# Graph attention over gathered edges: the index loads move from SyncE's queue to ScalarE's

**Profiler page.** One profiled execution on the slowest core, in us unless ns is written; L12 is line 12 of the kernel. 1 busy time (PEld: TensorE's weight loads), 2 busy tenths in 40 slices (PEclk: granted clock), 3 DMA queues, 4 the chain that ended last, 5 costly groups with the idle time before them and its releaser, 6 DMA issues. The chain is left out here.

```text
span 5461.2 us, 88133 instructions
## 1 busy us (share of the span) xinstructions
PE 4079.9 (75%) x26117; PEld 2170.9 (40%) x26117; DVE 1764.6 (32%) x4373; ACT 1363.6 (25%) x3251; POOL 1926.1 (35%) x2075
## 2 busy tenths in 40 slices
PE   6677777777777777777777777777776877787778
PEld 3333333333333333333333333333333544454445
DVE  5222222222222222222222222222223454545444
ACT  2122222222222222222222222222222332233223
POOL 2244444444444444444444444444442000000000
PEclk9777777777777777777777777777777777788778
DMA  5566666666666666666666666666665000000000
GB/s 191 153 168 168 166 171 165 168 165 168 169 172 164 168 167 174 169 166 168 170 172 164 174 163 172 166 172 166 169 168 158 14 14 20 14 14 20 14 14 7
DMA packets 875308, 729.32 MB, mean 134 GB/s; under 512 B 645283, under 2 KB 738916, under 8 KB 875252
## 3 DMA queue, kind: packets, MB, share of 16 engines
q0 software_dynamic: 159520, 523.41, 32.4%
q1 hardware_dynamic: 715732, 205.36, 17.6%
HBM read 696.10 MB, written 32.23 MB: 133 GB/s over the span
## 5 line engine op out<-in xcount | busy, mean ns | idle before, releaser
L604 POOL DMA_INDIRECT F<-kv_rows,srci x1970 | 1882.0, 955 | 2148.4 <-DMA srci<-in_src 1473.6
L818 PE MATMUL ring<-ident,F 128*128 128x128 f32 x3940 | 829.2, 334 | 745.0 <-ACT FT L758 673.2
L758 ACT ACTIVATE FT<-ring 128x512 f32<-128x512 f32 (+1 forms) x1182 | 582.6, 527 | 2995.5 <-remote 2058.6
L818 PEld LDWEIGHTS ring<-ident,F 128*128 128x128 f32 x3940 | 496.3, 164 | 1246.1 <-ACT FT L758 825.9
L850 PE MATMUL pZ<-F,PT 128*32 128x192 f32 x9408 | 805.2, 391 | 98.2 <-issue 97.2
L662 DVE COPY PT<-pPT 128x384 f32<-128x384 f32 x393 | 219.2, 558 | 1610.1 <-PE pPT L840 1221.3
L656 DVE TENSOR_REDUCE nmx<-pS 128x1 f32<-128x384 f32 x393 | 219.1, 558 | 1017.1 <-remote 534.6
L850 PEld LDWEIGHTS pZ<-F,PT 128*32 128x32 f32 x9408 | 283.7, 126 | 491.3 <-issue 449.7
L831 PE MATMUL pS<-FT,qh 128*32 128x320 f32 x3144 | 437.5, 643 | 14.6 <-issue 12.0
L834 PE MATMUL pS<-F,G 80*32 80x320 f32 x3144 | 415.3, 612 | 0.0
L1082 POOL DMA_DIRECT2D out_dram<-accb x6 | 5.7, 958 | 1072.6 <-DVEq L1247 1072.6
(11 more groups left out here) (196 smaller groups left out, 3828.8 us busy)
## 6 DMA issues: line engine op xcount, KB each, us to landing
F<-in_edge_attrT SPq DMA_DIRECT2D x788, 80.0 KB
F<-in_edge_attr SPq DMA_DIRECT2D x788, 64.0 KB
F<-kv_rows,srci POOLq DMA_INDIRECT x1970
F<-in_dst SPq DMA_DIRECT2D x788, 20.0 KB
srci<-in_src SPq DMA_DIRECT2D x790, 1.0 KB
srci<-in_src SPq DMA_DIRECT2D x790, 0.2 KB
F<-in_edge_attr SPq DMA_DIRECT2D x788, 16.0 KB
kv_rows<-kvs SPq DMA_DIRECT2D x7, 1792.0 KB, 6.4
```

The costliest lines, as they stand in the source:

```text
L604: pool.indirect_dma_start(out=F[s][:, t, 0:KV], out_offset=None, in_=kv_d, in_offset=bass.IndirectOffsetOnAxis(ap=srci[j % GB][:, t:t + 1] ...
L758: act.activation(FT[j % 2][:, :, t0 * P:t1 * P], ring[n % 2][:, 0:KD * w].rearrange("p (k e) -> p k e", e=w), ACT.Copy).then_inc(ring_empt ...
L818: m = pe.transpose(ring[n % 2][:, k * w + (t - t0) * P:k * w + (t - t0 + 1) * P], F[j][:, t, k * 3 * BLK:k * 3 * BLK + P], ident[:, :])
```

**Timings so far.**

| | before |
|---|---|
| median of runs | 5458.64 us |
| profiled execution, its time | 5462.82 us |
| its span | 5461.2 us |
| mean granted clock of TensorE | 0.779 |
| PE busy | 4079.9 us (75%) |
| POOL busy | 1926.1 us (35%) |
| ACT busy | 1363.6 us (25%) |
| PE busy, tenths in 40 slices | 6677777777777777777777777777776877787778 |
| POOL busy, tenths in 40 slices | 2244444444444444444444444444442000000000 |

**Task.**

```python
src, dst = (edge_index[0], edge_index[1])
q = (x @ Wq.T + bq).reshape(n, HEADS, C)
k = (x @ Wk.T + bk).reshape(n, HEADS, C)
v = (x @ Wv.T + bv).reshape(n, HEADS, C)
e = (edge_attr @ We.T).reshape(-1, HEADS, C)
alpha = jnp.sum(q[dst] * (k[src] + e), axis=-1) / np.sqrt(C)
amax = jax.ops.segment_max(alpha, dst, num_segments=n)
ex = jnp.exp(alpha - amax[dst])
denom = jax.ops.segment_sum(ex, dst, num_segments=n)
alpha = ex / (denom[dst] + 1e-16)
out = jax.ops.segment_sum((v[src] + e) * alpha[..., None], dst, num_segments=n)
```

**Change tried.** The four index loads of group j + 3 are issued by ScalarE, right behind its eviction of `Zs` for group j, instead of by SyncE behind the edge loads of group j + 2. ScalarE reads the start offsets it needs from the table `offs` at every fourth group, for four groups at a time; SyncE reads those of the edge loads alone. The loads ahead of the loop stay on SyncE.

```diff
+                def load_indices(eng, oa, ob, j):
+
+                    s, done = srci[j % GB], idx_landed[j % GB]
+                    eng.dma_start(s[:, 0:TO], a["src"][bass.ds(oa, TO * P)].rearrange("(t p) -> p t", p=P)).then_inc(done, 16)
+                    eng.dma_start(s[0:HP, TO:TO + 1], src_t[bass.ds(oa, HP)].rearrange("(p t) -> p t", t=1)).then_inc(done, 16)
+                    eng.dma_start(s[HP:P, TO:TO + 1], a["src"][bass.ds(ob, HP)].rearrange("(p t) -> p t", t=1)).then_inc(done, 16)
+                    eng.dma_start(s[:, TO + 1:T], src_b[bass.ds(ob, TO * P)].rearrange("(t p) -> p t", p=P)).then_inc(done, 16)
...
                     @block.sync
...
                                     if j % HB == 0:
-                                        at = starts(b * (2 * GB) + 2 * (j + 2), 2 * (HB + 1))
+                                        at = starts(mybir.EngineType.SP, b * (2 * GB) + 2 * (j + 2), 2 * HB)
...
                                     load_edges(at[k], at[k + 1], j + 2)
-                                    load_indices(at[k + 2], at[k + 3], j + 3)
...
-                            sp.wait_ge(idx_landed[2], done * IDX + IDX)
-                            sp.sem_inc(load_turns, 1)
...
                     @block.scalar
...
+                            act.wait_ge(pass_ready, ps + 1)
+                            act.sem_inc(index_turns, 1)
                             with act.Fori(0, NB) as b:
...
                                 for j in range(GB):
+                                    if j % HB == 0:
+                                        at = starts(mybir.EngineType.Activation, b * (2 * GB) + 2 * (j + 3), 2 * HB)
                                     for q in range(len(PAIRS)):
...
                                     act.activation(Zs[:, :], pZ[:, 0:ZW], ACT.Copy).then_inc(z_out, 1)
+                                    k = 2 * (j % HB)
+                                    load_indices(act, at[k], at[k + 1], j + 3)
...
+                            done = act.snap(ps * NB + NB)
+                            act.wait_ge(idx_landed[2], done * IDX + IDX)
+                            act.sem_inc(index_turns, 1)
```

More of the change, by code:

```diff
@@ L502, in build @@
                 slot_free = sem("slot_free")
-                load_turns, gather_turns = sem("load_turns"), sem("gather_turns")
+                load_turns, gather_turns, index_turns = sem("load_turns"), sem("gather_turns"), sem("index_turns")
                 neq_done, pass_ready = sem("neq_done"), sem("pass_ready")
@@ L521, in blocks_done, with starts @@
                     return eng.snap(((longest + (OW - 1)) // OW) * NB)
+                src_t, src_b = a["src"][TO * P:], a["src"][HP:]
+                def load_indices(eng, oa, ob, j):
[4 more added lines that the diff above has]
+                    eng.dma_start(s[:, TO + 1:T], src_b[bass.ds(ob, TO * P)].rearrange("(t p) -> p t", p=P)).then_inc(done, 16)
+                def starts(engine, first, n):
+                    _, at = nc.values_load_multi_w_load_instructions(
+                        offs[0:1, bass.ds(first, n)], engines=[engine], min_val=0, max_val=E,
+                        skip_runtime_bounds_check_because="clamped to E by the vector engine")
+                    return at
                 with nc.Block() as block:
@@ L525, in _ @@
                     def _(sp):
[L526 to L535, removed]
+                        dst_t, ea_t, ea_b = a["dst"], a["edge_attr"][TO * P:, :], a["edge_attr"][HP:, :]
                         def load_edges(oa, ob, j):
@@ L554, in load_q @@
                             sp.dma_start(qb[half][:, :, :], q_v[:, :, bass.ds(first, HP)]).then_inc(qb_landed[half], 16)
[L556 to L562, removed]
+                        at = starts(mybir.EngineType.SP, 0, 6)
                         for j in range(2):
-                            load_indices(at[2 * j], at[2 * j + 1], j)
+                            load_indices(sp, at[2 * j], at[2 * j + 1], j)
                         for i in range(2):
@@ L569, in _ @@
                             load_edges(at[2 * j], at[2 * j + 1], j)
-                        load_indices(at[4], at[5], 2)
+                        load_indices(sp, at[4], at[5], 2)
                         longest, loop = long_loop(sp)
```

**Predicted.** The prediction took SyncE's queue, through late gathered rows, to bound the group loop at 10.2 us a group; 1.7 us less for 392 groups, about 670 us, gave 4790 us, range 4480 to 5200.

**After the run.** The kernel now needs 58.6% more time.

The changed kernel takes 8645.81 us (median; 8640.75 to 8648.52) against 5454.84 us of the kernel before, timed beside it (5442.86 to 5458.69): a ratio of 1.5856, 95% interval 1.5839 to 1.5874. It is slower by 3191 us.

The account below looks back on a forecast made before the run.

Parts of the forecast that it names:

- SyncE's queue holds back the kernel before: Loop over groups: SyncE's queue, occupied for 94% of the window, issues twelve transfers a group, 9.87 us a round.
- the late arrival of gathered rows: Loop over groups: gathered rows' arrival sets the time; GpSimd idles 1243.4 us of 3500 us until indices land.
- taking four issues off SyncE frees it: SyncE's queue: four of twelve issues a group go, at some 0.8 us a transfer.
- The remaining issues: SyncE's queue: eight issues at 0.8 us make 6.4 us, with occasional q loads about 6.7 us a group.
- the issues fit into ScalarE's idle time: ScalarE behind its Zs eviction: about 3.2 us of issues per group fit into some 8.4 us of idle time.
- the strongest way to the other side: ScalarE: four issues taking 9.5 us delay each group's first eviction about 1.1 us, giving 5890 us; slower overall 0.08.
- no longer queue behind eight edge loads and land well before the next turn: Index loads in the group loop: freed from SyncE's edge loads, they land well before GpSimd's next gathers; no separate size.
- The gain that the move could bring: Loop over groups: 8.4 to 8.5 us a group, 1.7 us less for 392 groups, about 670 us.

**Why the prediction was wrong.**

The prediction said 4790 us, a gain; the kernel took 8645.81 us, where it had taken 5454.84 us.

The main cause: the change didn't only move the index loads to another queue, it moved their trigger by two groups. On SyncE they were issued when the products of group j - 2 were done (the counter of free slots starts at four and rises by one with each group done, and SyncE waits for j + 3); behind ScalarE's last eviction they are issued when the products of group j are done. The rows that they fetch, of group j + 3, are transposed by TensorE in the round of group j + 1, the very next one. So index loads, gathers, landing, transposes and products follow one another in a closed chain of 18.11 us (5.02 us from the first issue to the first gather, 4.99 us to the fifth, 3.70 us until its rows release TensorE, 4.40 us to the next issue), where a round was 10.10 us. The mean round after is 18.24 us, and the 8.14 us more, times 392 groups, are the 3191 us lost. Two runs show it from both sides: with the loads left on ScalarE but for group j + 5 the kernel took 5172.51 us, 0.94 of the time before; with the loads left on SyncE but held back until the products of group j were done it took 8411.49 us (one run).

Point by point:

- That SyncE's queue holds back the kernel before is borne out: occupied for 94% of the stretch from 500 to 4000 us, it issued twelve transfers a group; when the index loads were given a longer lead on that same queue, its last waits vanished, its edge loads came late, and the time rose by 0.9% to 5544.82 us. That the late arrival of gathered rows is the way by which it does so isn't shown: in that stretch of the kernel before, TensorE's largest wait is for ScalarE's evictions (598.0 us in 272 times), and the profile lists none for gathered rows.
- That taking four issues off SyncE frees it was right: its waits for slots rose from 199.6 us in 3500 us to 4182.1 us in 6000 us. The remaining issues, put at about 6.7 us a round, occupied it for 5.5 us ((6000 - 4182.1) / 329); with the loads left on ScalarE but for group j + 5, where rounds overlap again, it was 7.3 us (rounds of 9.34 us, less 730.8 us of waits in 363 of them). The Trainium skill says, on the page "DMA: Bandwidth & Descriptors", section "Issuing engines are not separate DMA queues", that loads issued from several engines run on the same 16 DMA engines, so that only the time of issuing is saved, usually small beside the transfer. For a single load the trace agrees: ScalarE takes 0.39 to 0.66 us to issue one, and it lands after 2.2 to 2.3 us (medians). For the round it isn't small, since the issues add up: the run with the loads for group j + 5 restores the distance that the kernel before had, and it took 5172.51 us against 5496.10 us of the kernel before beside it, 324 us less.
- That the issues fit into ScalarE's idle time was right: the four take 2.54 us in one round of the trace (3007.45 to 3009.99 us), where 3.2 us had been put down, and the strongest way to the other side, issues that hold ScalarE for 9.5 us, didn't occur. The kernel is slower by another way than the one named.
- That the indices "no longer queue behind eight edge loads and land well before the next turn" is the step that failed. They land no sooner after their issue, with GpSimd starting 3.07 us after the last of the four issues in one round of the trace, 2.87 us in one of before. And the next turn of the gathers isn't a fixed 10 us away: TensorE stands waiting for that very gather. The prediction saw ScalarE's 8.41 us of idle time before its first eviction as room for the issues; once the loads were put behind the last eviction, that idle time became the wait for their own result (14.49 us before the first eviction in one round). The program order, which was there to read, says so: the wait in front of the loads and the round in which their rows are used.
- The gain that the move could bring was over-sized too. With the distance restored (5172.51 us) the round is 9.34 us, not 8.4 to 8.5. TensorE's own work doesn't fill it: TensorE is busy for 2629.67 of the 3390 us from 500 to 3890 us. The gathers then wait for slots that its products free, 1025.3 us in that stretch. What holds these products back is open; the last section has what the trace shows of it.

**What to carry to other kernels.**

A load moved to another engine takes over that engine's place in program order: before costing the queue, read the condition in front of its new place, count the rounds from there to the first use, and add up the chain of issue, landing, dependent work and back; divided by the rounds it spans, that is a floor of the round. Here the sum was 18.11 us for a distance of one round, and the round took 18.24 us. It is a floor and no forecast: with the loads one group further ahead the chain spans two rounds, 9.05 us each, and the round took 10.57 us; with two groups more it spans three, 6.0 us each, and the round took 9.34 us. To relieve a queue and keep the distance, prefetch further ahead by as many groups as the trigger moves back, where the buffers allow it, as the eight index buffers did here (5172.51 us, against 5496.10 us before).

**What the runs showed of the hardware.**

Issuing from ScalarE costs it little and evenly: the first index load of a group took 386 to 433 ns, while on SyncE's full queue the same load took 2 to 1115 ns in the records of before. A gather's rows land late: TensorE was released 3.70 us after the start of the fifth gather in one round of the changed kernel, although one gather follows another in 1.25 us, so in a chain without overlap the landing weighs three quarters as much as the five gathers' issue (4.99 us).

With the loads left on ScalarE but for group j + 5 (5172.51 us), VectorE and ScalarE start almost together and long after the records of the TensorE work that they wait for, shortly after the gathers' last issue (timeline):

```profile
2007.69 1.29 PE L843 MATMUL pS<-F,G 80*32 80x320 f32 x8
...
2010.74 0.95 POOL L603 DMA_INDIRECT F<-kv_rows,srci  x1 [0.31 <-issue]
...
2012.78 0.56 DVE L655 TENSOR_REDUCE nmx<-pS 128x1 f32<-128x384 f32 x1 [4.48 <-remote]
2012.90 0.60 ACT L757 ACTIVATE FT<-ring 128x512 f32<-128x512 f32 x1 [6.95 <-PE ring L827]
```

The scores' products end at 2008.98 us by their record (2007.69 + 1.29), and the maximum over them begins 3.80 us later. The kernel before shows the same, and SyncE's issues, most of them 0.6 to 0.7 us apart, are now and then 1.4 to 2.1 us apart:

```profile
2000.27 0.66 PE L818 MATMUL ring<-ident,F 128*128 128x128 f32 x4
...
2005.52 0.60 ACT L758 ACTIVATE FT<-ring 128x512 f32<-128x512 f32 x1 [6.79 <-remote]
...
2010.51 0.69 SPq L548 DMA_DIRECT2D F<-in_edge_attr  x1
...
2012.63 0.01 SPq L549 DMA_DIRECT2D F<-in_edge_attr  x1
```

ScalarE's first eviction begins 4.59 us after the recorded end of the transposes that fill its source (2000.27 + 0.66). In one round of the changed kernel, where no gather is issued while TensorE transposes, the transposes end at 3022.27 us (3021.16 + 1.11) and the same eviction begins 0.03 us later, at 3022.30 us. Whether the products ran late or their signals did isn't told by the trace, and it wasn't tested; it may be what keeps the round at 9.34 us with the loads for group j + 5, and it may share in the 10.10 us of the kernel before, beside the number of SyncE's issues.
